# Attention context products in 32 pieces a pair of heads, values and context moved twice a batch, loop back edges with a prefetch hint

## The chip, the cores and the metric

The kernel runs on one core of one Trainium2 chip. The metric is the device time of one execution in microseconds, the median of several runs. TensorE multiplies matrices, VectorE and ScalarE work elementwise and read TensorE's results from PSUM, GpSimd works elementwise on SBUF, and SyncE issues the DMAs. Each engine runs its own instruction stream, and the streams are held together by semaphores.

## What is computed

A transformer layer on 16 batches of 512 tokens, 256 features, 16 heads of 16 features, with adaptive layer norms around it: attention with relative position terms, then a mixture of 32 experts. The change lies in the attention; cut to that part, the reference is:

```python
b, t, c = x.shape                      # 16, 512, 256
scale = 1.0 / jnp.sqrt(jnp.asarray(D_K * SCALE_FACTOR, x.dtype))
Q = _heads(x @ Wq.T + bq)              # heads: 16 of 16 features
K = _heads(x @ Wk.T + bk)
V = _heads(x @ Wv.T + bv)
rel = jnp.arange(t)[None, :] - jnp.arange(t)[:, None]
rel_pos = jnp.clip(rel + ATT_SPAN, 0, 2 * ATT_SPAN - 1)
p2c_pos = jnp.clip(-rel + ATT_SPAN, 0, 2 * ATT_SPAN - 1)
scores = jnp.einsum('bhqd,bhkd->bhqk', Q, K) * scale
c2p = jnp.einsum('bhqd,shd->bhqs', Q, pos_key) * scale
c2p = jnp.take_along_axis(c2p, rel_pos[None, None, :, :], axis=-1)
p2c = jnp.einsum('bhkd,shd->bhks', K, pos_query) * scale
p2c = jnp.take_along_axis(p2c, p2c_pos[None, None, :, :], axis=-1)
scores = scores + c2p + jnp.swapaxes(p2c, -1, -2)
probs = jax.nn.softmax(scores, axis=-1)
ctx = jnp.einsum('bhqk,bhkd->bhqd', probs, V)
```

## The kernel before

Five stages run one after the other: a setup, the projections (which leave queries and keys in `stack` and the values in `vals`, both in HBM), the attention (lines 575 to 938), a stage that normalises the context and does the output projection and the router, and the experts.

**The attention's loop.** Each engine has its own loop over the 16 batches (`Fori(0, TURNS)`), with one batch written out in the body: 16 heads of 4 query blocks of 128 rows, 64 steps, numbered k. The 8 pairs of heads share value tiles. An engine's stream is in a fixed order, and nothing is reordered by a planner. In step k:

- *score* (L880 to L899): TensorE computes the scores of tile t = k + 6 (128 queries by 512 keys) in PSUM bank `b_S[t % 2]`: one or two products of `st` (L890, L892), and two or three transposes of `PS`, the sheared position table, added on top (L896). It waits for the bias of tile t - 2.
- *turn* (L901 to L907): four transposes of 128x128 of the exponentials of tile tr = k + 4, into `b_T`. It waits for the exponentials of tr and for ScalarE's copy of tile tr - 2.
- *generate* (L868 to L878), in two of four steps: half of the position tables of a head five ahead, into `b_C` and `b_P`.
- *context* (L926 to L938): for head n = k // 4 and key block kb = k % 4, one matmul of the values (128 keys by 32 or 17 columns) with the transposed probabilities `probsT` (128 keys by 512 queries), float32, added up over kb in `b_X[pair % 2]`, rows 0 to 31 for the even head and 32 to 48 for the odd one. For the even head the 32 columns take 15 of the odd head's along, and those rows are not used. At kb = 0 it waits for ScalarE's copy of the head's last block (L928), and at the first step of a pair for VectorE's copy of the pair before last (L932) and for the values (L933).

VectorE adds the other sheared table `CS` to the scores and finds the row's extreme (*bias*, L838; its mask and minimum come out as `negmax`), copies `b_C` to `genC` (L827), and at the end of each pair copies the context out of PSUM to `cx` (L864), after `summed` and after the earlier store of this buffer has ended. ScalarE computes the exponentials (L794), copies `b_P` to `genP` (L787) and `b_T` to `probsT` (L802). GpSimd fixes a corner of each generated table (L767, L772).

SyncE issues, per head: the load of a later head's `st` (L658), six loads that bring the tables back sheared from the HBM scratch, three heads ahead of use (L689, L695), and two writes of generated tables (L675), each of which first waits for GpSimd. In every second head it also waits for `paired`, stores the finished pair's context in two DMAs (L703), and loads the values of the pair after next (L665), 68 KB.

`cx` and `val` are double buffers by pairs. GpSimd clears `cx` once at the stage's start (L754, L755), and VectorE waits for that before its first copy (`zeroed`, L845).

## Time and profile before

| | us |
|---|---|
| median of 3 runs (6096.3 to 6109.4) | 6108.85 |
| profiled execution, its own time | 6109.98 |
| its span, first to last instruction | 6108.2 |

| engine | busy us | share of span |
|---|---|---|
| TensorE products | 5579.7 | 91% |
| TensorE weight loads | 3857.1 | 63% |
| VectorE | 2847.1 | 47% |
| ScalarE | 2624.6 | 43% |
| GpSimd | 1647.3 | 27% |

The attention takes the span from about 634 us to 3320 us. In the rows, PE is TensorE's products, PEld its weight loads, DVE VectorE, ACT ScalarE, POOL GpSimd, SPq the queue that SyncE issues DMAs from. A row of a timeline gives start, duration, engine, line, operation, the tile written and the tiles read, and the shape; "x4" means four instructions merged into one row, whose duration runs from the first start to the last end; in brackets stands idle time ahead of it and what ended it. Products on TensorE are pipelined: one starts before the last has ended, and the recorded durations overlap. So distances between starts tell what a product costs. Idle time of an engine that is not the bottleneck costs nothing. "issue" is idle time in which the engine waited for nothing that the profile shows.

### The profile page before, as it was taken

The numbers are of one execution on the slowest core, as the hardware profiler recorded it, in microseconds if no ns is written. First come the engines' busy times: TensorE is split into PE (matmuls) and PEld (weight loads), VectorE is DVE, ScalarE is ACT, GpSimd is POOL, SyncE is SP. The second block draws the span as 40 slices with busy tenths as digits, with TensorE's granted clock in tenths as the row PEclk, the third lists the DMA queues.
The fourth block names the chain that finished last, engine by engine and source line by source line (L and its number), as shares of the span: only waits on it lengthen the run. The fifth ranks groups of instructions, "written<-read, shape, count | busy, mean of one in ns | idle before, by whom it ended". The sixth has DMA issues, their size and how long they took to land. (4 is left out here: it accounts for less than half of the span.)

```text
span 6108.2 us, 99141 instructions
## 1 busy us (share of the span) xinstructions
PE 5579.7 (91%) x28129; PEld 3857.1 (63%) x28129; DVE 2847.1 (47%) x5633; ACT 2624.6 (43%) x4228; POOL 1647.3 (27%) x1446
## 2 busy tenths in 40 slices
PE   5553999999999999999997778999999999999999
PEld 3443555555555555555554666888888888888888
DVE  3432444444444444444443674545554555555555
ACT  0111555555555555555554113434343434344434
POOL 0002333333333333333332122222222222222222
PEclk7776999999999999999998668999999999999999
DMA  4445888888888888888886333333333333333333
GB/s 123 158 169 180 238 237 243 240 240 239 242 240 241 244 240 243 239 242 240 242 242 198 115 110 129 107 120 108 119 104 122 104 124 105 124 107 121 106 121 109
DMA packets 789700, 1065.24 MB, mean 174 GB/s; under 512 B 59070, under 2 KB 642655, under 8 KB 789178
## 3 DMA queue, kind: packets, MB, share of 16 engines
q1 hardware_dynamic: 789130, 1060.61, 56.3%
q8 instruction: 148, 2.42, 0.2%
q14 instruction: 246, 2.02, 0.1%
q10 hardware_dynamic: 176, 0.20, 0.0%
HBM read 680.17 MB, written 380.42 MB: 174 GB/s over the span
## 5 line engine op out<-in xcount | busy, mean ns | idle before, releaser
L838 DVE CUSTOM_DVE_ANT_0 at_scores<-at_bS,at_CS 128x512 f32<-128x512 f32 x1030 | 711.5, 692 | 1485.3 <-PE at_bS L896 1440.4
L794 ACT ACTIVATE at_probs<-at_scores,at_negmax 128x512 f32<-128x512 f32 x1030 | 743.4, 722 | 1229.4 <-DVE at_negmax L838 1225.2
L937 PE MATMUL at_bX<-at_probsT,at_val 128*32 128x512 f32 (+1 forms) x2048 | 1066.5, 602 | 0.0
L1398 POOL TENSOR_TENSOR ex_wlo<-ex_raw,ex_whi 128x768 fp32r<-128x768 f32 x266 | 493.2, 1855 | 1693.5 <-ACT ex_whi L1425 1693.5
L1441 ACT ACTIVATE ex_hidhi<-ex_hid 128x512 fp32r<-128x512 f32 x528 | 333.9, 632 | 1072.1 <-DVE ex_hid L1462 1029.6
L1456 DVE SCALAR_TENSOR_TENSOR ex_gated<-ex_pu,ex_raw,ex_silu 128x512 f32<-128x512 f32 x528 | 396.6, 751 | 721.8 <-ACT ex_silu L1437 547.9
L767 POOL TENSOR_TENSOR at_tri_val<-at_tri,at_genC 128x384 f32<-128x384 f32 x260 | 216.2, 832 | 1739.4 <-DVE at_genC L827 1739.2
L1502 PE MATMUL ex_po<-ex_whi,ex_hidhi 128*128 128x256 f32 x2112 | 610.4, 289 | 24.6 <-DVE ex_hidlo L1465 22.2
L905 PE MATMUL at_bT<-at_ident,at_probs 128*128 128x128 f32 x4112 | 619.9, 273 | 3.6 <-ACT at_probsT L802 3.6
L802 ACT ACTIVATE at_probsT<-at_bT 128x512 f32<-128x512 f32 x1028 | 599.1, 583 | 0.0
L1502 PE MATMUL ex_po<-ex_wlo,ex_hidhi 128*128 128x256 f32 x2112 | 598.8, 284 | 0.0
L1502 PE MATMUL ex_po<-ex_whi,ex_hidlo 128*128 128x256 f32 x2112 | 598.7, 283 | 0.0
L1465 DVE TENSOR_TENSOR ex_hidlo<-ex_hid,ex_hidhi 128x512 fp32r<-128x512 f32 x528 | 372.9, 706 | 410.2 <-ACT ex_hidhi L1441 410.2
L890 PEld LDWEIGHTS at_bS<-at_st 64*128 64x128 f32 x772 | 141.8, 184 | 661.9 <-DVE at_negmax L838 413.6
L896 PE MATMUL at_bS<-at_ident,at_PS 128*128 128x128 f32 x2575 | 509.6, 296 | 0.0
L905 PEld LDWEIGHTS at_bT<-at_ident,at_probs 128*128 128x128 f32 x4112 | 483.3, 141 | 5.5 <-ACT at_probs L794 5.0
L1502 PEld LDWEIGHTS ex_po<-ex_whi,ex_hidhi 128*128 128x128 f32 x2112 | 403.5, 191 | 99.3 <-issue 59.6
L1462 DVE TENSOR_TENSOR ex_hid<-ex_gated,ex_share 128x512 f32<-128x512 f32 x528 | 448.4, 849 | 18.2
L1502 PEld LDWEIGHTS ex_po<-ex_wlo,ex_hidhi 128*128 128x128 f32 x2112 | 404.6, 192 | 15.5
L1502 PEld LDWEIGHTS ex_po<-ex_whi,ex_hidlo 128*128 128x128 f32 x2112 | 405.6, 192 | 0.0
L1489 PE MATMUL ex_pg<-ex_hhi,ex_whi 128*128 (+1 forms) x1060 | 337.8, 399 | 52.8 <-issue 35.0
L896 PEld LDWEIGHTS at_bS<-at_ident,at_PS 128*128 128x128 f32 x2575 | 264.2, 141 | 181.3 <-issue 111.8
(194 smaller groups left out, 8984.8 us busy)
## 6 DMA issues: line engine op xcount, KB each, us to landing
ex_share<-wT SPq DMA_DIRECT2D x267, 512.0 KB, 4.3
scrC<-at_genC SPq DMA_DIRECT2D x260, 512.0 KB, 4.4
scrP<-at_genP SPq DMA_DIRECT2D x260, 512.0 KB, 4.4
ex_raw<-in_wexp SPq DMA_DIRECT2D x267, 385.0 KB, 3.1
at_CS<-scrC SPq DMA_DIRECT2D x518, 160.0 KB, 3.5
at_PS<-scrP SPq DMA_DIRECT2D x518, 160.0 KB, 3.9
at_CS<-scrC SPq DMA_DIRECT2D x259, 256.0 KB, 4.4
at_PS<-scrP SPq DMA_DIRECT2D x259, 256.0 KB, 4.3
```

The source lines that it names most:

```text
L794: nc.scalar.activation(probs[t % 2][:, :], scores[t % 2][:, :], ACT.Exp, bias=negmax[:, qb:qb + 1], scale=-1.0).then_inc(exped, 1)
L802: nc.scalar.activation(probsT[n % 2][:, :, qb * P:(qb + 1) * P], b_T[tr % 2][:, :] .rearrange("p (k q) -> p k q", q=P), ACT.Copy).then_inc ...
L838: nc.vector.tensor_tensor_reduce(out=scores[t % 2][:, :], in0=b_S[t % 2][:, :], in1=CS[n % NB][:, qb, :], scale=-SCALE, scalar=BIG, op0=AL ...
L896: mm = nc.tensor.matmul(b_S[t % 2][:, kb * P:(kb + 1) * P], PS[n % NB][:, kb, q], ident[:, :], start=False, stop=True, is_transpose=True, ...
L905: mm = nc.tensor.transpose(b_T[tr % 2][:, kb * P:(kb + 1) * P], probs[tr % 2][:, kb * P:(kb + 1) * P], ident[:, :])
L937: nc.tensor.matmul(b_X[u][32 * h:32 * h + rows, :], val[u][:, kb, DKS * h:DKS * h + rows], probsT[h][:, kb, :], start=kb == 0, stop=kb == ...
L1398: nc.gpsimd.tensor_tensor(w_lo[j][:, :], raw[j][:, 0:WCOLS], w_hi[j][:, :].bitcast(F32), ALU.subtract).then_inc(w_split, 1)
L1456: nc.vector.scalar_tensor_tensor(out=gated[h][:, :], in0=p_u[h][:, :], scalar=raw[j][:, WCOLS + 1:WCOLS + 2], in1=silu[h][:, :], op0=ALU.a ...
L1462: nc.vector.tensor_tensor(hid[h][:, :], gated[h][:, :], share[j][:, h * T:(h + 1) * T], ALU.mult).then_inc(steps, 1)
L1465: nc.vector.tensor_tensor(hid_lo[h][:, :], hid[h][:, :], hid_hi[h][:, :].bitcast(F32), ALU.subtract).then_inc(split, 1)
L1489: mm = nc.tensor.matmul(bank[:, :], w[j][:, c0 + c * I:c0 + (c + 1) * I], x[:, bass.ds(blk % 2 * PAR + h * DC + c, 1), :].squeeze(1), star ...
L1502: mm = nc.tensor.matmul(o, x[h][:, s], w[j][:, w0], start=False, stop=True, skip_group_check=True)
```

## The change

Three edits, all in the attention.

**Context products.** The one matmul of 512 columns of a step becomes four of 128 columns. Piece qb takes the queries of block qb and writes to PSUM rows 32 qb and up, at columns 0 to 127 for the even head and 128 to 255 for the odd one; so a pair has 32 pieces where it had 8 products. Only the last piece of a step raises `summed`. VectorE's copy out takes 128 rows by 256 columns in place of 49 rows by 512.

**Values and context twice a batch.** `val[u]` and `cx[u]` hold four pairs each. The values are loaded in one DMA for four pairs (after head 3 for the second half of this batch, after head 11 for the first half of the next), and the context of four pairs is stored in four DMAs, one for each query block, in runs of 512 bytes. TensorE waits for the values, and VectorE for the stores, at the first pair of a half only.

```diff
@@ -591,7 +591,7 @@
 
         st = [sb(f"at_st{u}", [P, 2, T], F32R) for u in range(SLOTS // 2)]
         tab = sb("at_tab", [P, PAIRS, 2, S], F32R)
-        val = [sb(f"at_val{u}", [P, TT, 2 * DKS]) for u in range(2)]
+        val = [sb(f"at_val{u}", [P, PAIRS // 2, TT, 2 * DKS]) for u in range(2)]
         genC = [sb(f"at_genC{i}", [P, TT, S]) for i in range(NB)]
         genP = [sb(f"at_genP{i}", [P, TT, S]) for i in range(NB)]
         CS = [sb(f"at_CS{i}", [P, TT, T]) for i in range(NB)]
@@ -600,7 +600,7 @@
         probs = [sb(f"at_probs{i}", [P, T]) for i in range(2)]
         probsT = [sb(f"at_probsT{i}", [P, TT, T]) for i in range(2)]
         negmax = sb("at_negmax", [P, TT])
-        cx = [sb(f"at_cx{u}", [32 + DKS, T]) for u in range(2)]
+        cx = [sb(f"at_cx{u}", [P, H // 2, P]) for u in range(2)]
         b_C, b_P = ps("at_bC"), ps("at_bP")
         b_S = [ps(f"at_bS{i}") for i in range(2)]
         b_T = [ps(f"at_bT{i}") for i in range(2)]
@@ -621,8 +621,12 @@
 
         settled = sem("at_settled")
         PIECES = 3
-        STORES = 2
+        STORES = TT
         block = ctx.enter_context(nc.Block())
+
+        def turns(eng):
+
+            return nc.Fori(0, TURNS, engines=[eng.engine], hint_back_edge=True)
 
         def rows_of(n, count=64):
 
@@ -659,11 +663,11 @@
                              d["stack"][bass.ds((it * H + n) % (B * H), 1)].squeeze(0).rearrange("z r t -> r z t"))\
                     .then_inc(head_in[n % SLOTS], 16)
 
-            def load_vals(b, pair):
-
-                u = pair % 2
-                sp.dma_start(val[u][:, :, :].rearrange("p t e -> p (t e)"),
-                             d["vals"][bass.ds(b, 1)].squeeze(0)[:, pair % PAIRS]).then_inc(val_in[u], 16)
+            def load_vals(b, u):
+
+                sp.dma_start(val[u][:, :, :, :].rearrange("p g t e -> p g (t e)"),
+                             d["vals"][bass.ds(b, 1)].squeeze(0)[:, u * PAIRS // 2:(u + 1) * PAIRS // 2])\
+                    .then_inc(val_in[u], 16)
 
             def write(it, n):
 
@@ -697,11 +701,11 @@
                                          [[PITCH - 1, P], [3 * P * PITCH - P, 2], [1, EDGE]]))\
                         .then_inc(sheared[k][i], 16)
 
-            def store(b, pair):
-                u = pair % 2
-                for j in range(2):
-                    sp.dma_start(d["ctxd"][bass.ds(b * H + 2 * pair + j, 1)].squeeze(0),
-                                 cx[u][32 * j:32 * j + DKS, :]).then_inc(ctx_out[u], 16)
+            def store(b, u):
+                for qb in range(TT):
+                    sp.dma_start(d["ctxd"][bass.ds(b * H + u * H // 2, H // 2), :, qb * P:(qb + 1) * P]
+                                 .rearrange("h r q -> r h q"),
+                                 cx[u][32 * qb:32 * qb + DKS, :, :]).then_inc(ctx_out[u], 16)
 
             for n in range(LOAD):
                 load_head(0, n)
@@ -711,28 +715,25 @@
                 write(0, n)
             for n in range(SHEAR):
                 shear(0, n)
-            with sp.Fori(0, TURNS) as it:
+            with turns(sp) as it:
                 for n in range(H):
 
                     sp.wait_ge(scored, at(it * TILES + TT * (n + 1)))
                     load_head(it, n + LOAD)
                     shear(it, n + SHEAR)
                     write(it, n + AHEAD)
-                    if n % 2:
-
-
-                        pair = n // 2
-                        sp.wait_ge(paired, at(it * PAIRS + pair))
-                        if pair:
-                            store(it, pair - 1)
-                        else:
-                            store((it + TURNS - 1) % TURNS, PAIRS - 1)
-                        if pair:
-                            load_vals((it + (pair + 1) // PAIRS) % TURNS, pair + 1)
-                        else:
-                            load_vals(it, 1)
+                    if n == 3:
+
+
+                        sp.wait_ge(paired, at(it * PAIRS))
+                        store((it + TURNS - 1) % TURNS, 1)
+                        load_vals(it, 1)
+                    if n == 11:
+                        sp.wait_ge(paired, at(it * PAIRS + PAIRS // 2))
+                        store(it, 0)
+                        load_vals((it + 1) % TURNS, 0)
             sp.wait_ge(paired, at(TURNS * PAIRS))
-            store(TURNS - 1, PAIRS - 1)
+            store(TURNS - 1, 1)
             for n in range(SLOTS):
                 sp.wait_ge(head_in[n], dma_at(use(TURNS, n, SLOTS) + (n < LOAD)))
             for n in range(NB):
@@ -740,8 +741,8 @@
                     sp.wait_ge(sheared[k][n], dma_at(PIECES * (use(TURNS, n, NB) + (n < SHEAR))))
                     sp.wait_ge(written[k][n], dma_at(use(TURNS, n, NB) + (n < AHEAD)))
             for u in range(2):
-                sp.wait_ge(val_in[u], dma_at(TURNS * PAIRS // 2 + 1 - u))
-                sp.wait_ge(ctx_out[u], dma_at(STORES * (TURNS * PAIRS // 2 + u)))
+                sp.wait_ge(val_in[u], dma_at(TURNS + 1 - u))
+                sp.wait_ge(ctx_out[u], dma_at(STORES * (TURNS + u)))
 
         @block.gpsimd
         def _(pool):
@@ -751,8 +752,8 @@
             for cs in range(NB):
                 nc.gpsimd.memset(CS[cs][:, :, :], 0.0)
                 nc.gpsimd.memset(PS[cs][:, :, :], 0.0)
-            nc.gpsimd.memset(cx[0][:, :], 0.0)
-            nc.gpsimd.memset(cx[1][:, :], 0.0).then_inc(zeroed, 1)
+            nc.gpsimd.memset(cx[0][:, :, :], 0.0)
+            nc.gpsimd.memset(cx[1][:, :, :], 0.0).then_inc(zeroed, 1)
             pool.wait_ge(consts, 16 * 2)
 
             def fix(it, n):
@@ -774,7 +775,7 @@
 
             for n in range(AHEAD):
                 fix(0, n)
-            with pool.Fori(0, TURNS) as it:
+            with turns(pool) as it:
                 for n in range(H):
                     fix(it, n + AHEAD)
 
@@ -811,7 +812,7 @@
                     p_copy(*before[t])
                 if t >= 2:
                     copy(0, t - 2)
-            with act.Fori(0, TURNS) as it:
+            with turns(act) as it:
                 for k, t, tr, g, half in steps():
                     exp(it, t)
                     if half is not None:
@@ -850,7 +851,7 @@
                 bias(0, t)
                 if t in before:
                     c_copy(*before[t])
-            with dve.Fori(0, TURNS) as it:
+            with turns(dve) as it:
                 for k, t, tr, g, half in steps():
                     bias(it, t)
                     if half is not None:
@@ -858,10 +859,12 @@
                     if k % (2 * TT) == 2 * TT - 1:
 
                         pair = k // (2 * TT)
-                        u = pair % 2
+                        u, g = pair // (PAIRS // 2), pair % (PAIRS // 2)
                         dve.wait_ge(summed, at(it * TILES + k + 1))
-                        dve.wait_ge(ctx_out[u], dma_at(STORES * (it * (PAIRS // 2) + pair // 2 + u)))
-                        nc.vector.tensor_copy(cx[u][:, :], b_X[u][0:32 + DKS, :]).then_inc(paired, 1)
+                        if g == 0:
+                            dve.wait_ge(ctx_out[u], dma_at(STORES * (it + u)))
+                        nc.vector.tensor_copy(cx[u][:, 2 * g:2 * g + 2, :], b_X[pair % 2][:, 0:2 * P]
+                                              .rearrange("p (h q) -> p h q", h=2)).then_inc(paired, 1)
 
         @block.tensor
         def _(pe):
@@ -917,7 +920,7 @@
                     generate(*before[t])
                 if t >= 2:
                     turn(0, t - 2)
-            with pe.Fori(0, TURNS) as it:
+            with turns(pe) as it:
                 for k, t, tr, g, half in steps():
                     score(it, t)
                     turn(it, tr)
@@ -927,15 +930,20 @@
                     if kb == 0:
                         pe.wait_ge(copied, at(it * TILES + k + TT))
                     pair = n // 2
-                    u = pair % 2
+                    u, g = pair // (PAIRS // 2), pair % (PAIRS // 2)
                     if k % (2 * TT) == 0:
                         pe.wait_ge(paired, at(it * PAIRS + pair - 1))
-                        pe.wait_ge(val_in[u], dma_at(it * (PAIRS // 2) + pair // 2 + 1))
+                        if g == 0:
+                            pe.wait_ge(val_in[u], dma_at(it + 1))
 
                     h = n % 2
                     rows = DKS if h else 32
-                    nc.tensor.matmul(b_X[u][32 * h:32 * h + rows, :], val[u][:, kb, DKS * h:DKS * h + rows],
-                                     probsT[h][:, kb, :], start=kb == 0, stop=kb == TT - 1).then_inc(summed, 1)
+                    for qb in range(TT):
+                        mm = nc.tensor.matmul(b_X[pair % 2][32 * qb:32 * qb + rows, h * P:(h + 1) * P],
+                                              val[u][:, g, kb, DKS * h:DKS * h + rows],
+                                              probsT[h][:, kb, qb * P:(qb + 1) * P],
+                                              start=kb == 0, stop=kb == TT - 1)
+                    mm.then_inc(summed, 1)
 
 
 def build_post(nc, d):
```

## Rows read from the trace of the kernel before

**Rows 1.** Busy time by stretch; ends: granted clock, DMA share, GB/s.

```profile
634.00:3320.00 2686.00, 2671.93 (x12535) 1381.95 (x12535) 1140.89 (x2687) 1480.31 (x2559) 921.89 (x1020) 1.00 0.82 240
...
1989.50:2000.00 10.50, 10.50 (x51) 5.46 (x50) 4.14 (x10) 5.89 (x11) 3.65 (x6) 1.00 0.95 265
```

**Rows 2.** Waits from 634 to 3320 us: total us, times, longest.

```profile
PE at_bS L890 <- issue: 9.2, 9, 1.6
...
DVE at_scores L838 <- PE at_bS L896: 1418.7, 992, 3.5
...
ACT at_probs L794 <- DVE at_negmax L838: 1206.8, 1004, 4.9
...
SPq L675 <- POOL at_genP L772: 317.3, 240, 1.4
```

**Rows 3.** Timeline of TensorE over a head, weight loads last.

```profile
1990.85 1.03 PE L937 MATMUL at_bX<-at_probsT,at_val 128*17 128x512 f32 x2
...
2000.71 0.60 PE L905 MATMUL at_bT<-at_ident,at_probs 128*128 128x128 f32 x4
2001.24 1.04 PE L937 MATMUL at_bX<-at_probsT,at_val 128*32 128x512 f32 x2
2002.22 0.44 PE L890 MATMUL at_bS<-at_st 64*128 64x384 f32 x1
...
2011.68 1.03 PE L937 MATMUL at_bX<-at_probsT,at_val 128*17 128x512 f32 x2
2012.64 0.44 PE L890 MATMUL at_bS<-at_st 64*128 64x384 f32 x1
...
2001.24 0.14 PEld L937 LDWEIGHTS at_bX<-at_probsT,at_val 128*32 128x32 f32 x2 [0.17 <-issue]
...
2001.24 0.11 PEld L937 LDWEIGHTS at_bX<-at_probsT,at_val 128*32 128x32 f32 x1 [0.17 <-issue]
```

**Rows 4.** Groups of instructions by shape, 634 to 3320: busy us, mean ns.

```profile
L905 PE MATMUL at_bT<-at_ident,at_probs 128*128 128x128 f32 x4092 | 614.5, 273 | 3.6 <-ACT at_probsT L802 3.6
...
L937 PE MATMUL at_bX<-at_probsT,at_val 128*32 128x512 f32 x1024 | 537.8, 607 | 0.0
...
L905 PEld LDWEIGHTS at_bT<-at_ident,at_probs 128*128 128x128 f32 x4092 | 479.2, 141 | 5.0 <-ACT at_probs L794 5.0
...
L864 DVE COPY at_cx<-at_bX 49x512 f32<-49x512 f32 x127 | 86.7, 683 | 74.3 <-PE at_bX L937 74.3
```

**Rows 5.** Timeline of ScalarE and VectorE beside the first step of rows 3.

```profile
2000.15 0.58 ACT L802 ACTIVATE at_probsT<-at_bT 128x512 f32<-128x512 f32 x1
...
2001.10 0.69 DVE L838 CUSTOM_DVE_ANT_0 at_scores<-at_bS,at_CS 128x512 f32<-128x512 f32 x1 [0.30 <-PE at_bS L896]
```

**Rows 6.** DMA from 634 to 3320; then stores and values, min/median/max.

```profile
q1 hardware_dynamic: 608012, 640.74, 81.4%
...
at_PS<-scrP SPq DMA_DIRECT2D x510, 160.0 KB, 3.9
...
L703 SPq DMA_DIRECT2D ctxd<-at_cx x258: 239/287/642, 645.7 to 3321.5; - x129
...
DMA to landing us min/median/max: 4.5/5.9/12.1
```

**Rows 7.** The clearing of one context buffer at the stage's start, ns.

```profile
L755 POOL MEMSET at_cx<- x1: 517/517/517, 590.3 to 590.3; 49x512 f32 x1
```

**Rows 8.** Timeline around a back edge, and the same product seven batches later.

```profile
1982.30 0.69 DVE L838 CUSTOM_DVE_ANT_0 at_scores<-at_bS,at_CS 128x512 f32<-128x512 f32 x1 [3.48 <-PE at_bS L896]
...
1979.07 0.38 PE L890 MATMUL at_bS<-at_st 64*128 64x256 f32 x1 [1.09 <-issue]
...
1979.50 0.55 PE L896 MATMUL at_bS<-at_ident,at_PS 128*128 128x128 f32 x3
...
1980.41 1.05 PE L937 MATMUL at_bX<-at_probsT,at_val 128*32 128x512 f32 x2
...
3155.02 0.62 PE L937 MATMUL at_bX<-at_probsT,at_val 128*32 128x512 f32 x1
```

## The prediction

> **What bounds the kernel now.** I read the page first, where TensorE is the only engine over half busy, then the busy time by stretch, to see which stage the diff touches and what it is short of. The attention stage runs from 634 to 3320 us, 2686 of the 6108.2 us span; in it TensorE is busy 2671.9 us, VectorE 1141, ScalarE 1480, GpSimd 922, and the DMA engines 82% of the time [rows 1]. TensorE's granted clock there is 1.00, the 2.4 GHz level, so no time lies in the clock. TensorE is idle 2686 - 2671.9 = 14 us in all, and the largest entry in its list of waits is 9.2 us [rows 1, 2]: none of the four semaphore waits ahead of a step's work ends late, and the other engines wait for TensorE (VectorE 1419 us for scores, ScalarE 1207 us behind VectorE) [rows 2]. So in this stage a nanosecond taken off TensorE's stream is a nanosecond of the kernel, until the next limit: DMA, at 0.82 x 2686 = 2203 us of engine time.
>
> The order of matmuls over one head (four steps) then tells what a step is made of [rows 3]: score, turn, in two steps of four also generate, and last the two products of L937. A head takes 2011.68 - 2001.24 = 10.44 us, the one before 10.39 (it starts at 1990.85): 2.60 us a step [rows 3].
>
> **Part 1, the context products.** Each context matmul is two instructions on the engine, 2048 in 1024 steps; one of 32 columns lasts 607 ns [rows 4]. Durations overlap, so starts are what counts. Four transposes of 128 columns last 0.60 us together and 0.27 one, hence they start (0.60 - 0.27) / 3 = 0.11 us apart [rows 3, 4]. The two 512-column products last 1.04 together and 0.61 one: 0.43 to 0.44 apart, four times 0.11 [rows 3, 4]. The next group starts 2002.22 - 2001.24 = 0.98 us after the first product (2012.64 - 2011.68 = 0.96 for the 17-column ones) [rows 3]. So of 0.98 us, 0.87 is two streams of 0.43 to 0.44, and 0.10 goes at the two ends. That a change of the array's shape costs about 0.10 is seen beside it: from the last transpose (start 2000.71 + 3 x 0.11 = 2001.04) to the first context product is 0.20 us instead of 0.11 [rows 3].
>
> After the change one step has four pieces of 128 columns, each again two instructions, eight in place of two. What they cost has no row: a piece's 32 weight columns go to another quarter of the array than its neighbour's, and nowhere in the trace do two neighbouring products do that. Bounds from the rows:
> - No overlap: 8 x 0.11 + 0.10 = 0.98 us. The same columns in smaller portions; nothing won or lost, if the weights of a piece load beside the stream before it, as those of the transposes do (a load lasts 141 ns and products still start 0.11 apart [rows 3, 4]).
> - Four quarters side by side: two rounds, 2 x 0.11 + 0.03 + 0.10 = 0.35 us, where 0.03 is the lead of the first 32-column weights (two loads busy 0.14, one 0.11 [rows 3, 4]).
> - Neighbours overlap only: the instructions are started in their order, and the second of a piece must follow its first in the same quarter (that is the 0.44 seen now). The next piece's first can start as soon as this one's second has started, since it uses other columns and other PSUM partitions. Each piece then adds one slot of 0.11 in place of two: 5 x 0.11 + 0.03 + 0.10 = 0.68, with the unrounded 0.109 about 0.67 us.
>
> I take the third. It needs only what rows show, starting in order and one product a quarter at a time, plus one thing that they don't show, that quarters run independently; the 0.10 paid on entering and leaving these 32-column products [rows 3] says that the array is already set up differently for them than for the 128-column ones. Gain 0.31 us a step, x 1024 = 317 us.
>
> The Trainium skill bears on this. "TensorEngine Tiling (Array Packing)", Key Properties, says that different tiles can load weights and multiply in parallel; "TensorE: Matmul & The Clock Gate", Part 3, adds that packed matmuls start some 4 ns apart, which would be the second bound, 0.35 us. The same Part 3 speaks against the change: it says that a weight load overlaps running matmuls only where the row group differs, and here all four pieces use all 128 rows, so each piece would wait for its weights. No row of this trace decides between them.
>
> More instructions: 12 more a step on TensorE (6 loads, 6 products), none elsewhere. The whole stage has 12535 products in 2686 us [rows 1]; loads are issued 0.03 us apart where nothing holds them [rows 3], so 16 instructions need at most 0.48 us of issue, under 0.67.
>
> **What becomes late next.** ScalarE's copy that the first context product of a head waits for ends at 2000.15 + 0.58 = 2000.73, and the product starts at 2001.24: 0.51 us to spare [rows 3, 5]. One context group lies between, so 0.31 goes off it and 0.20 is left. With the full overlap 0.63 goes and 0.12 us is lost once a head, 31 us in all. Scores and turns have margins of over 2 us: VectorE's bias of a step starts at 2001.10, ends at 2001.79, and the score that needs it is two steps on [rows 5]. Per head ScalarE is busy 1480 / 256 = 5.8 us, VectorE 4.5, GpSimd 3.6, all under 9.2.
>
> DMA: 2203 us of engine time over 2686 - 339 = 2347 us is a share of 0.94. The shears are issued three heads ahead and land in 4 us [rows 6], so bursts are absorbed, and stretches of 0.95 stand in the trace with TensorE fully busy [rows 1]. I cost it at nothing, with up to 80 us above if packets get slower.
>
> **Part 2, values twice a batch.** Per batch 8 loads and 16 stores become 2 and 8: SyncE issues 14 DMAs fewer, at 0.24 to 0.64 us for a store [rows 6]. The five issues of heads 3 and 11 now stand together ahead of the next head's load and shears, and hold these up by at most 5 x 0.64 = 3.2 us (2 stores and a load stood there on every other head). SyncE has the room: it waited 317 us for GpSimd's tables alone [rows 2], and shears are used two heads later, so this costs nothing. The new loads are asked for 23 steps before use; now one lands in 5.9 us, 12.1 at most [rows 6], and four times the bytes (272 KB at 240 GB/s, 1.1 us) change nothing. VectorE's wait for stored context, ahead of its copy, has the next steps' biases queued behind it, and these feed ScalarE; but it is for stores issued 20 and more steps earlier. Stores now go in portions of 512 bytes instead of 2 KB: 17408 packets in place of 4352. At the mean 57 ns of a packet (81.4% of 16 x 2686 us over 608012) [rows 6] that is at most 13056 x 57 ns / 16 = 47 us of the 483 us that the DMA engines are free; no time in the forecast. VectorE's copy shrinks from 512 to 256 columns, 683 ns [rows 4] to some 0.4 over 128 copies, beside TensorE's next score; nothing.
>
> GpSimd clears two buffers of twice the columns at the stage's start, 0.52 us each now, and VectorE's first copy waits for just this [rows 7]: at twice the size up to 2 x 0.52, +1 us.
>
> **Part 3, the back edge.** At 1979 TensorE is idle 1.09 us for nothing that the trace shows, and VectorE 3.48 us: the scores it waits for were complete at 1979.50 + 0.55 = 1980.05, its bias starts at 1982.30 [rows 8]. How much of it is time of the kernel: the first context product of a batch starts at 1980.41, that of seven batches later at 3155.02 [rows 3, 8]: 1174.6 us, against 7 x 16 heads of 10.415 = 1166.5. So 8.1 / 7 = 1.2 us an edge there; the early edges are longer (TensorE's longest such wait is 1.6 [rows 2]), I take 22 us for all. The armed prefetch should take nearly all of it: between 0 and -22, I take -22, since after the speed-up a stall of VectorE would otherwise cost more, not less. "Runtime: NRT & Kernel Launch", Instruction fetch mechanics, says that a taken branch to a page not held must be fetched first; the rows above agree.
>
> **The sum**, against the profiled execution, 6109.98 us (1.8 outside its span, and 1.1 above the median of 6108.85, so one base serves): -317 - 22 + 1 = -338, **5772 us**. Its own range, 5730 to 5860: a better start of pieces below, slower DMA packets or a slot of 0.13 a piece (weights in line) above.
>
> **The rivals.**
> - *Four quarters at once.* 0.63 us x 1024 = 645 off, but DMA would have 2203 us of work in 2041: it ends at DMA's floor, so 483 us off for the stage, 5625 us. Against it: starts in order within a piece's pair. Chance 0.07.
> - *Pieces one after the other, weights hidden.* 0.98 as now; only the back edge counts: 6110 - 21 = 6089, between 6080 and 6120. For it: neighbouring products of the trace start one stream length apart, never less [rows 3]. Chance 0.20.
> - *Slower: each change of quarter stops the stream.* It takes the place of the overlap: three changes a step, at the 0.10 us that a change of shape costs [rows 3], give +0.30 us, x 1024 = 307, less 21: 6396 us. If only the 0.03 of weights shows each time it is +92 - 21, 6181; if the whole tail of a product (0.27 - 0.11 = 0.16) shows, 6580 (the rule on row groups in the Trainium skill's "TensorE: Matmul & The Clock Gate", Part 3, would end there). It decides from 0.01 us a change, where it eats the back edge's gain. Chance 0.20.
>
> **How the numbers follow.** The forecast has 0.53. A measurement of this kernel can tell about 0.2% from no change, 12 us. Faster: 0.53 + 0.07 and 0.14 of the serial case (its 6089 is 0.3% below) = 0.74; same: the other 0.06; slower: 0.20. The range from 5620 to 6120 takes in the first three cases, 0.8.
>
> **What would show it.** The changed profile should have a context group of eight products that takes 0.67 us from its first start to the next group's; a head of 9.2 us; a DMA share of about 0.94 in the stage, GB/s near 275; no idle of VectorE over 3 us at the start of a batch; TensorE still without waits. If starts stay 0.11 apart through all eight, the serial case holds; if they leave gaps at each new quarter, the slower one; if TensorE waits for sheared tiles, DMA is the bound. The experts' stage from 3400 on shouldn't move.

## The result: slower, and the profile after

The changed kernel takes 6237.88 us (median of 4 runs, 6226.99 to 6287.37), the kernel before 6105.85 on the same chip: a ratio of 1.0235, 95% interval 1.0197 to 1.0273. The forecast was 5772 us, 5.5% faster; it is 2.4% slower. That it is slower is beyond the noise; whether by more than 2% the interval leaves open.

The busy time by stretch of the changed kernel, with [rows 1] to compare: first the attention stage but for its end (it now runs to about 3450), then four stretches of it. The columns are TensorE, its weight loads, VectorE, ScalarE and GpSimd, each with its number of instructions, then granted clock, DMA share and GB/s.

```profile
634.00:3440.00 2806.00, 2532.76 (x18630) 1717.43 (x18630) 1108.58 (x2680) 1499.96 (x2554) 927.89 (x1024) 0.77 0.79 229
...
1060.00:1080.00 20.00, 19.64 (x183) 13.43 (x181) 10.25 (x27) 14.38 (x25) 9.88 (x11) 1.00 0.90 257
...
1112.00:1118.00 6.00, 3.81 (x38) 2.48 (x35) 2.10 (x6) 3.40 (x6) 2.90 (x4) 1.00 0.07 21
1126.50:1138.00 11.50, 9.10 (x51) 5.72 (x50) 3.21 (x7) 4.10 (x7) 3.62 (x4) 0.50 0.89 249
1170.00:1200.00 30.00, 30.00 (x160) 20.13 (x161) 9.11 (x22) 13.43 (x23) 9.00 (x10) 0.50 0.85 245
```

TensorE's busy time fell from 2672 to 2533 us, but its idle time rose from 14 to over 270, and the granted clock fell from 1.00 to 0.77. Since the clock has two levels, 0.77 means that 2 x (1 - 0.77) = 46% of the stage ran at 1.2 GHz. In the stretch from 1170 to 1200 TensorE is busy all the time and still at the half clock.

The timeline of TensorE after, two context groups (they answer to the first products of [rows 3]):

```profile
2001.47 0.43 PE L942 MATMUL at_bX<-at_probsT,at_val 128*32 128x128 f32 x8
2001.83 0.32 PE L893 MATMUL at_bS<-at_st 64*128 64x128 f32 x1
...
2002.69 0.60 PE L908 MATMUL at_bT<-at_ident,at_probs 128*128 128x128 f32 x4
2003.22 0.42 PE L942 MATMUL at_bX<-at_probsT,at_val 128*32 128x128 f32 x8
2003.58 0.38 PE L893 MATMUL at_bS<-at_st 64*128 64x256 f32 x1
```

Eight products take 0.36 us from the first start to the next group's, where two took 0.98. That is the bound for four quarters side by side, not the 0.68 that I took. One step is here 2003.22 - 2001.47 = 1.75 us.

Then the same groups over four steps, first at the full, then at the half clock:

```profile
1066.05 0.41 PE L942 MATMUL at_bX<-at_probsT,at_val 128*17 128x128 f32 x8
...
1072.07 0.42 PE L942 MATMUL at_bX<-at_probsT,at_val 128*32 128x128 f32 x8 [0.28 <-ACT at_probsT L803]
1074.32 0.43 PE L942 MATMUL at_bX<-at_probsT,at_val 128*32 128x128 f32 x8
...
1183.82 0.65 PE L942 MATMUL at_bX<-at_probsT,at_val 128*32 128x128 f32 x8
...
1197.71 0.63 PE L942 MATMUL at_bX<-at_probsT,at_val 128*17 128x128 f32 x8
```

1074.32 - 1066.05 = 8.27 us a head, 2.07 a step, 0.53 less than before; 1197.71 - 1183.82 = 13.89 a head, 3.47 a step. The old kernel's 2.60 lies between, and the mix of the two, with the waits, is above it. What the clock costs can be estimated from these rows: 46% of 2806 us are 1290 us, room for 370 steps of 3.47 us, and each of them is 1.40 us longer than at the full clock. That makes 520 us, against 273 us of idle time.

The waits of TensorE in the stage ([rows 2] had 9.2 us as the longest entry: total, times, longest), and SyncE's two longest:

```profile
PE at_bC L879 <- DMA at_st<-stack: 150.8, 25, 10.2
PE at_bS L895 <- DMA at_PS<-scrP: 96.4, 67, 3.0
PE at_bX L942 <- ACT at_probsT L803: 12.5, 61, 0.3
...
SPq L687 <- DMA scrC<-at_genC: 325.8, 132, 4.6
SPq L693 <- DMA scrC<-at_genC: 195.4, 70, 4.1
```

And the place where the 10 us come from, SyncE's queue around the first half's stores, with the product that waits for it:

```profile
1106.52 10.81 SPq L706 DMA_DIRECT2D ctxd<-at_cx  x4
1117.57 2.79 SPq L668 DMA_DIRECT2D at_val<-vals  x1
1120.65 0.33 SPq L662 DMA_DIRECT2D at_st<-stack  x1
...
1125.94 0.79 PE L879 MATMUL at_bC<-at_tab,at_st 64*128 64x256 f32 x2 [10.05 <-DMA at_st<-stack]
```

Four stores hold the queue for 10.81 us and the values behind them for 2.79; before, two stores and a load took 1.6. In 1112 to 1118 the DMA share is 0.07, one engine of 16, at 21 GB/s. The head's load comes only at 1120.65, TensorE stands still for 10.05 us, and behind that the clock is at 0.50. VectorE's copies and the values, which a half now loads at once, are not late: TensorE's waits have no entry for either.

### The profile page after: what moved, and what is told of

Its sections match the earlier page's. It is cut to its first block and busy times, and to the rows that moved or that the text cites. A ratio compares the mean times of both kernels' runs of the same rounds, so it can differ in the third digit from the quotient of the medians.

```text
span 6230.3 us, 110551 instructions
## 1 busy us (share of the span) xinstructions
PE 5430.9 (87%) x34273; PEld 4189.3 (67%) x34273; DVE 2810.8 (45%) x5633; ACT 2648.8 (43%) x4228; POOL 1652.3 (27%) x1446
## 5 line engine op out<-in xcount | busy, mean ns | idle before, releaser
L908 PE MATMUL at_bT<-at_ident,at_probs 128*128 128x128 f32 x4112 | 766.6, 319 | 0.0
L908 PEld LDWEIGHTS at_bT<-at_ident,at_probs 128*128 128x128 f32 x4112 | 614.0, 169 | 0.4 <-issue 0.4
L899 PE MATMUL at_bS<-at_ident,at_PS 128*128 128x128 f32 x2575 | 611.0, 344 | 0.0
L942 PE MATMUL at_bX<-at_probsT,at_val 128*32 128x128 f32 (+1 forms) x8192 | 501.9, 324 | 20.3 <-ACT at_probsT L803 12.5
L895 PE MATMUL at_bS<-at_st 48*128 48x512 f32 (+3 forms) x1030 | 420.9, 409 | 111.1 <-DMA at_PS<-scrP 110.9
L828 DVE COPY at_genC<-at_bC 128x512 f32<-128x512 f32 x522 | 360.8, 691 | 284.9 <-PE at_bC L879 261.1
L879 PE MATMUL at_bC<-at_tab,at_st 64*128 64x256 f32 x1044 | 311.9, 385 | 189.9 <-DMA at_st<-stack 183.4
L899 PEld LDWEIGHTS at_bS<-at_ident,at_PS 128*128 128x128 f32 x2575 | 311.7, 163 | 224.6 <-issue 176.0
```

The source lines that it names most:

```text
L895: nc.tensor.matmul(b_S[t % 2][:, qb * P:T], st[u][right, 0, q], st[u][right, 1, qb * P:T], start=qb == 0, stop=True, skip_group_check=True)
L899: mm = nc.tensor.matmul(b_S[t % 2][:, kb * P:(kb + 1) * P], PS[n % NB][:, kb, q], ident[:, :], start=False, stop=True, is_transpose=True, ...
L908: mm = nc.tensor.transpose(b_T[tr % 2][:, kb * P:(kb + 1) * P], probs[tr % 2][:, kb * P:(kb + 1) * P], ident[:, :])
L942: mm = nc.tensor.matmul(b_X[pair % 2][32 * qb:32 * qb + rows, h * P:(h + 1) * P], val[u][:, g, kb, DKS * h:DKS * h + rows], probsT[h][:, k ...
```

## The experiments

I had two theories of the slowness: A, the stores, which keep one DMA engine and SyncE busy; B, the pace, since TensorE's step at the full clock (2.02 to 2.07 us) is shorter than what DMA needs (2203 us / 1024 = 2.15 [rows 1]). Each run is compared with runs of the kernel before on the same chip, so ratios and not medians are to be set side by side. The stretches of the stage that are shown (640 to 3100, say) leave out its end, and in some runs it ends earlier than in others.

### The stores in 16 rows and 1

```diff
-                    sp.dma_start(d["ctxd"][bass.ds(b * H + u * H // 2, H // 2), :, qb * P:(qb + 1) * P]
-                                 .rearrange("h r q -> r h q"),
-                                 cx[u][32 * qb:32 * qb + DKS, :, :]).then_inc(ctx_out[u], 16)
+                    for r0, r1 in ((0, DK), (DK, DKS)):
+                        sp.dma_start(d["ctxd"][bass.ds(b * H + u * H // 2, H // 2), r0:r1, qb * P:(qb + 1) * P]
+                                     .rearrange("h r q -> r h q"),
+                                     cx[u][32 * qb + r0:32 * qb + r1, :, :]).then_inc(ctx_out[u], 16)
```

> The changed kernel, with each context store cut in two: rows 0 to 15 of a query block (16 rows) and row 16 alone; nothing else. Theory A (stores): in the changed kernel the four stores of 17 rows hold SyncE's queue for 10.8 us twice a batch, with DMA at a share of 0.07, one engine of 16; tables and heads then come late, TensorE stands still for up to 10 us and falls to the half clock. A expects the 16-row stores to spread over the engines: a store issue under 0.7 us, no wait of TensorE for at_st, granted clock over 0.95 in the attention, a step of 2.15 to 2.25 us, 5640 to 5750 us in all. Theory B (pace): the four-way products make a step of 2.03 us at the full clock, DMA needs 2.15, so TensorE runs into waits and the half clock whatever the stores do. B expects the clock to stay below 0.85 and 6100 to 6230 us.

Measured: 6109.87 us, ratio 0.9973 (0.9943 to 1.0003), against 1.0235 for the changed kernel. A store issue has a median of 0.69 us, where it had 2.9. The busy time by stretch of this kernel, the stage and then three stretches in a row:

```profile
640.00:3100.00 2460.00, 2384.91 (x17323) 1617.25 (x17321) 1030.08 (x2492) 1392.44 (x2372) 858.08 (x948) 0.77 0.85 242
1056.00:1116.00 60.00, 58.97 (x541) 40.15 (x539) 31.81 (x78) 42.37 (x73) 25.39 (x28) 1.00 0.87 243
1118.00:1208.00 90.00, 90.00 (x475) 60.56 (x475) 28.69 (x69) 38.70 (x65) 25.09 (x28) 0.50 0.77 213
1210.00:1286.00 76.00, 74.61 (x685) 51.01 (x684) 39.97 (x99) 54.03 (x94) 32.63 (x36) 1.00 0.89 253
```

Between the second and the third lies one stall, of 1.49 us, and its waits in the stage are few:

```profile
PE at_bS L896 <- DMA at_PS<-scrP: 49.1, 36, 3.5
PE at_bX L943 <- ACT at_probsT L804: 11.4, 59, 0.3
PE at_bC L880 <- DMA at_st<-stack: 3.9, 4, 2.2
...
1117.40 0.68 PE L896 MATMUL at_bS<-at_st 48*128 48x512 f32 x1 [1.49 <-DMA at_PS<-scrP]
```

So A is right in its mechanism: of the 151 us of waits for heads 3.9 are left, and 2.6% of the time went with them. Its time (5640 to 5750) and its clock are missed. The clock stayed at 0.77 and the time lies in B's range. For 90 us after a stall of 1.5, TensorE is busy 90.00 of 90 us at 1.2 GHz, with DMA at 0.77: nothing makes it wait, it is only slow.

### The stores' cost by itself, in the old kernel

```diff
+                    if n in (3, 11):
+                        for qb in range(TT):
+                            sp.dma_start(d["extra"][n // 8, :, :, qb * P:(qb + 1) * P].rearrange("h r q -> r h q"),
+                                         extra[32 * qb:32 * qb + DKS, :, :]).then_inc(extra_out, 16)
```

> The kernel before with, in heads 3 and 11, four more stores of the changed kernel's shape (17 rows, 8 runs of 512 bytes each) from a tile of zeros to HBM that nobody reads; the products are the old ones, a step of 2.60 us. Theory A (stores): SyncE is held 10 to 12 us twice a batch here too, the head loads behind it come late by about that much, TensorE waits some us each time and drops its clock for a while: 6150 to 6300 us. Theory B (pace): a step of 2.60 leaves SyncE room to catch up, and without the faster products nothing is lost: within 15 us of the kernel before.

Measured: 6584.79 us, ratio 1.0777 (1.0715 to 1.0838). SyncE's queue, and what TensorE waits for in the stage:

```profile
1165.96 9.73 SPq L725 DMA_DIRECT2D extra<-at_extra  x4
1175.97 3.15 SPq L705 DMA_DIRECT2D ctxd<-at_cx  x2
...
PE at_bX L945 <- DMA at_val<-vals: 273.8, 31, 9.0
```

On this chip the kernel before takes 6131.98, so the stores cost 453 us (the 478 in the next expectation comes from another chip's time). That is more than A had expected, and by another wait: not the heads but a pair's values come late, 31 times by 8.8 us on the mean. Behind each such stall the clock is at the half level for a while, but with the old products for 24 us at most. Then the same added stores cut in 16 rows and 1, with no other difference:

> e3_extra_stores with each added store of 17 rows cut into 16 rows and 1: the same bytes in the same 512-byte runs to the same place, twice as many DMAs. Theory A (a DMA of 17 rows runs on one engine of 16): the 478 us that the added stores cost fall to under 30, 6115 to 6160 us here. Rival: the packets of 512 bytes or SyncE's issue time are what costs, then it stays above 6400 us.

Measured: 6140.58 us, ratio 1.0039 (1.0021 to 1.0057). The same bytes in the same runs of 512 cost 0.4% where they cost 7.8%. Neither the size of the packets nor the number of DMAs (twice as many here) is what costs, but that a store of 17 rows has 136 packets. The old stores have 17 rows too, but only one packet a row, and their issues last 0.24 to 0.64 us [rows 6]. The Trainium skill, "DMA: Bandwidth & Descriptors", under "How many engines (k)", says that a DMA is split over the largest number of engines up to 16 that divides the size of the slowest dimension on both of its sides: 17 gives one. This pair of runs and the share of 0.07 agree.

### Part 1 alone

The pieces with the copy that goes with them, in the kernel before: values and context still once a pair, the context in four stores of 17 rows and two runs each, no hint.

```diff
-                for j in range(2):
-                    sp.dma_start(d["ctxd"][bass.ds(b * H + 2 * pair + j, 1)].squeeze(0),
-                                 cx[u][32 * j:32 * j + DKS, :]).then_inc(ctx_out[u], 16)
+                for qb in range(TT):
+                    sp.dma_start(d["ctxd"][bass.ds(b * H + 2 * pair, 2), :, qb * P:(qb + 1) * P]
+                                 .rearrange("h r q -> r h q"),
+                                 cx[u][32 * qb:32 * qb + DKS, :, :]).then_inc(ctx_out[u], 16)
```

> The kernel before with the four-piece products and the copy that goes with them, nothing else: values loaded once a pair, context stored once a pair in four stores of 17 rows with two runs of 512 bytes each, no hint. Theory A (stores): a pair's stores hold SyncE for some 3 us instead of 10.8, which it can make up; TensorE doesn't wait for at_st, the clock stays over 0.9, 5680 to 5800 us. Theory B (pace): TensorE runs ahead of DMA as in the changed kernel, clock 0.75 to 0.85, 6100 to 6250 us.

Measured: 6393.54 us, ratio 1.0446 (1.0423 to 1.0468), slower than the whole change. Its stage and its longest waits:

```profile
640.00:3500.00 2860.00, 2673.49 (x18407) 1812.38 (x18400) 1097.88 (x2647) 1487.28 (x2522) 912.85 (x1008) 0.72 0.76 223
...
PE at_bX L940 <- DMA at_val<-vals: 133.2, 57, 5.8
PE at_bS L892 <- issue: 45.4, 15, 4.3
```

A was wrong here: smaller bursts are not harmless, since the pair's values land late behind them. B missed too: the clock (0.72) is a little below its range and the time above it. So this run doesn't show the pieces by themselves: its stores also have 17 rows, now with 34 packets each. The pieces with the old values and stores cut in 16 rows and 1 were not run. The second row is the back edges: 15 of them, 3.0 us each, where the old products had made 9.2 us in all [rows 2].

### The hint

```diff
+        def turns(eng):
+
+            return nc.Fori(0, TURNS, engines=[eng.engine], hint_back_edge=True)
...
-            with pe.Fori(0, TURNS) as it:
+            with turns(pe) as it:
```

The same for the other four engines. In the kernel before:

> The kernel before, with the back-edge hint on all five engines' attention loops and nothing else. My step in the prediction: 22 us of 6110 go (1.2 to 1.6 us an edge), 6080 to 6095 us, and VectorE's idle of 3.5 us at a batch's start falls under 1.7. Rival: TensorE has caught up within the batch anyway, or the hint costs as much as it brings: 6100 to 6110 us.

Measured: 6118.05 us, ratio 0.9972 (0.9962 to 0.9983), which is 17 us, near the 22 of my step; the absolute range that I wrote belongs to the first chip's times. VectorE's list of waits has no idle for no shown reason left, where it had 42.9 us over 13 edges; the longest idle is 3.1 us, so the 1.7 that I named was not reached. And without the hint in the kernel with split stores:

> e1_split without the back-edge hint. In the kernel before the hint was worth 17 us. With the faster products an edge stalls TensorE 1 to 2 us with the same risk of a half-clock stretch as a stall on DMA: 60 to 200 us slower than e1_split. Rival: stalls are so many that 15 more add only themselves, 15 to 30 us.

Measured: 6137.80 us, ratio 1.0028 (0.9996 to 1.0059), against 0.9973 with it. That is 0.55%, 34 us, but the intervals overlap, so that the hint is worth more after the change is not shown. The 34 us lie outside both ranges, 60 to 200 and 15 to 30, close to the rival's. Its waits have 38.8 us at the edges, 14 times.

### Useless work that makes the kernel faster

If TensorE is slow because it outruns DMA and then sits at the half clock, more work should help. Two ways of adding the same time to a step of the split-store kernel:

```diff
-                for kb in range(TT):
+                for kb in tuple(range(TT)) * 2:
                     mm = nc.tensor.transpose(b_T[tr % 2][:, kb * P:(kb + 1) * P],
```

> The split-store kernel (e1_split) with the four transposes of each turn issued twice into the same place: 0.44 us more of TensorE a step at the full clock, all of it transposes. In e1_split TensorE stands still only 75 us in the attention, yet is at the half clock for 1287 of 2696 us, in stretches of 75 to 106 us that begin after a stall of 0.9 to 1.5 us. Theory C (kind of work): what brings the clock back is long product streams, which the pieces took away; then transposes don't help, half-clock stretches stay tens of us long, clock under 0.85, 6250 to 6700 us. Theory D (stalls only): TensorE falls to the half clock because it outruns DMA (2.02 against 2.15 us a step); at 2.46 us a step it doesn't stall, clock over 0.95, 5960 to 6000 us.

```diff
+                    nc.tensor.matmul(b_X[pair % 2][0:rows, 2 * P:4 * P], val[u][:, g, kb, DKS * h:DKS * h + rows],
+                                     probsT[h][:, kb, 0:2 * P], start=False, stop=True, skip_group_check=True)
                     for qb in range(TT):
```

> e1_split with one more context product a step, of 256 columns, into PSUM columns that nobody reads: 0.43 us more of TensorE a step at the full clock, the same time as in e5_turns_twice, but a stream of products. Theories C and D both: no stalls at 2.46 us a step, clock over 0.95, 5960 to 6000 us, faster than the kernel before although it does more. If the clock stays under 0.85 here, both are wrong and the four quarters running side by side are themselves what lowers it.

Measured: 5951.93 us, ratio 0.9715 (0.9698 to 0.9731), and 5956.00 us, ratio 0.9718 (0.9696 to 0.9740). Both stages, in this order:

```profile
640.00:3100.00 2460.00, 2439.49 (x22207) 1817.55 (x22207) 1095.86 (x2619) 1453.67 (x2495) 907.35 (x1000) 0.99 0.88 255
```

```profile
640.00:3100.00 2460.00, 2431.97 (x20285) 1604.37 (x20287) 1086.80 (x2629) 1452.77 (x2505) 907.15 (x1002) 0.99 0.88 256
```

Theory C, that transposes don't help, falls: they do as well as products. Both times are a few us below D's range. With 0.44 us more in each step the clock is at 0.99, and the kernel is 2.6% faster than with nothing added.

The first expectation has picked the long stretches. The trace of e1_split has 27 at the half clock in the stage, from 3 to 106 us and 46 us on the mean.

### Two pieces of 256 columns

```diff
-                    for qb in range(TT):
-                        mm = nc.tensor.matmul(b_X[pair % 2][32 * qb:32 * qb + rows, h * P:(h + 1) * P],
+                    for qb in range(2):
+                        mm = nc.tensor.matmul(b_X[pair % 2][32 * qb:32 * qb + rows, h * 2 * P:(h + 1) * 2 * P],
...
-                                              probsT[h][:, kb, qb * P:(qb + 1) * P],
+                                              probsT[h][:, kb, qb * 2 * P:(qb + 1) * 2 * P],
```

> e1_split with two pieces of 256 columns in place of four of 128 (two quarters of the array side by side), the copy and the stores to match. A context group takes 2 x 0.21 + 0.13 = 0.56 us, a step 2.22 us at the full clock, just over DMA's 2.15. Theory C: more time in products than e1_split and fewer stalls, clock 0.9 to 1.0, 5720 to 5900 us. Theory D: DMA at a share of 0.96 still lets stalls through, each followed by tens of us at half clock: 5950 to 6100 us.

Measured: 5863.14 us, ratio 0.9580 (0.9551 to 0.9609). Clock 0.94 and DMA share 0.92 from 640 to 3000. The time lies in C's range and below D's; since the two runs before had already taken C's cause away, what holds is its "fewer stalls" at best, and D's "each followed by tens of us" does not. A group takes 0.54 us, where 0.56 was worked out (a timeline of this kernel):

```profile
2001.00 0.61 PE L943 MATMUL at_bX<-at_probsT,at_val 128*17 128x256 f32 x4
2001.54 0.50 PE L896 MATMUL at_bS<-at_st 48*128 48x512 f32 x1
```

### The bursts taken apart

```diff
-                    if n == 3:
+                    if n == 1:
                         sp.wait_ge(paired, at(it * PAIRS))
-                        store((it + TURNS - 1) % TURNS, 1)
                         load_vals(it, 1)
...
+                    if n - 2 in {0: (0,), 2: (1,)}:
+                        store((it + TURNS - 1) % TURNS, 1, {0: (0,), 2: (1,)}[n - 2])
```

> e7_two_pieces with its burst taken apart: the values of a half are loaded after heads 1 and 9, and the four stores of a half go two after head 2, two after head 4 (and 10, 12), instead of five DMAs in a row after heads 3 and 11. In e7 that burst holds SyncE 5 us, and TensorE's longer stalls on at_PS come every 77 us, half a batch. Theory E (burst): these stalls go, the half clock with them (259 us of the stage there), 5740 to 5820 us. Rival F (DMA's throughput): at 2.22 us a step the tables come late anyway, so nothing changes: 5845 to 5885 us.

> e1_split (four pieces) with the burst taken apart in the same way, two stores after each of heads 2 to 5 and 10 to 13, values after 1 and 9. Theory E: if bursts cause its stalls, the clock rises over 0.9 and it takes 5650 to 5800 us, the fastest of all. Rival F: with 2.02 us a step at the full clock TensorE catches up with DMA (2.15) and stalls without any burst; the clock stays near 0.76 in the stage: 6050 to 6130 us.

Measured: two pieces 5813.91 us, ratio 0.9492 (0.9474 to 0.9510); four pieces 5956.11 us, ratio 0.9731 (0.9694 to 0.9768), where e1_split had 0.9973. The four executions of the last kernel spread widely, from 5937.60 to 6027.18 us. The stage with two pieces and with four:

```profile
640.00:3000.00 2360.00, 2297.09 (x14356) 1416.25 (x14356) 1125.64 (x2645) 1463.99 (x2520) 912.17 (x1007) 0.96 0.93 268
```

```profile
640.00:3000.00 2360.00, 2297.86 (x17538) 1561.76 (x17537) 1040.52 (x2522) 1404.48 (x2403) 869.80 (x961) 0.81 0.89 256
```

With two pieces the time is in E's range, 0.9% less than with the burst, but the half clock did not go: the stage still has 216 us of it, where e7_two_pieces has 289. With four, both theories missed the time: the burst was worth 2.4%, but the clock is at 0.81 all the same. TensorE is busy the same 2297 us in both, and with four pieces gets less done in them.

### Four pieces at the pace of two

What stayed open was whether four quarters at once lower the clock by themselves.

```diff
-                for kb in range(TT):
+                for kb in (0, 1) + tuple(range(TT)):
                     mm = nc.tensor.transpose(b_T[tr % 2][:, kb * P:(kb + 1) * P],
```

> e10_four_pieces_spread with two of each turn's four transposes issued twice: 0.22 us more a step, so 2.24 us at the full clock, the pace of e9_two_pieces_spread (2.22). Theory G (pace): e10 is slow because its shorter steps run into DMA and then recover the clock late; at e9's pace it does as e9 does: 5810 to 5870 us, clock in the stage over 0.93. Theory H (four quarters at once lower the clock by themselves): the clock stays under 0.88 and it takes 5950 to 6100 us.

Measured: 5823.33 us, ratio 0.9511 (0.9491 to 0.9530), the same as two pieces within the intervals. Its stage and waits:

```profile
640.00:3000.00 2360.00, 2282.13 (x20485) 1638.06 (x20483) 1111.60 (x2656) 1470.02 (x2531) 916.57 (x1011) 0.98 0.92 269
...
PE at_bS L896 <- DMA at_PS<-scrP: 75.8, 114, 2.3
```

Theory G holds, H falls: the same four pieces run at a clock of 0.98 when a step has 0.22 us more in it. But the kernel without the added transposes waits less, not more (from 640 to 3000):

```profile
PE at_bS L896 <- DMA at_PS<-scrP: 34.2, 37, 1.8
```

So theory D's "stalls only" doesn't explain the low clock. Stalls of over 1 us are about as many in both, 22 without the added work and 19 with it, and the longest is the longer one with it, 2.3 us against 1.8. What differs is how long the half clock lasts behind one. Here is such a stretch and what follows it, first in the kernel without the added transposes, then in the kernel with them; ahead of it lies a stall of 1.18 us in the one and of 1.24 in the other:

```profile
1604.00:1732.00 128.00, 128.00 (x676) 85.93 (x675) 40.44 (x97) 55.51 (x93) 35.29 (x39) 0.50 0.76 210
1734.00:1754.00 20.00, 19.75 (x183) 13.47 (x180) 11.09 (x27) 14.19 (x26) 7.26 (x8) 1.00 0.90 247
```

```profile
1631.50:1641.00 9.50, 9.50 (x55) 6.67 (x55) 2.14 (x6) 3.89 (x7) 3.62 (x4) 0.50 0.91 268
1642.00:1662.00 20.00, 20.00 (x185) 14.32 (x184) 10.13 (x24) 13.18 (x23) 7.28 (x8) 1.00 0.92 271
```

After a like stall the clock is back after 10 us in the one kernel and after 130 in the other, and TensorE is busy all that time in both. From 640 to 3000, the half-clock stretches last 36 us on the mean without the added transposes and 8 with them, never more than 10.2. (That is one profiled execution of each, but the clock over the whole execution divides them in every run: 0.85 to 0.86 without, 0.93 with.) They are short also in the two kernels with 0.44 us of useless work, 10.2 us at most, and after stalls of 9 us with the old products, 24 at most. So it is what fills the step that decides how long TensorE stays at the half clock, not how long the stall was. Length of step alone doesn't say it all: the two wide pieces, at the same pace, have stretches of 19 us on the mean and up to 41. What it is in a step that brings the clock back stays open.

## Why the prediction was wrong

- *What bounds the kernel* was right: the stage was TensorE's, with DMA next at 2.15 us a step.
- *Part 1, "I take the third".* Mis-sized, in the kernel's favour: 0.36 us a group and not 0.68. I argued that a piece's second product must follow its first before the next piece can start. In the trace the eight go within 0.36 us, which leaves no room for more than two rounds of 0.11. Of the two statements that I set side by side, the Trainium skill's "TensorEngine Tiling (Array Packing)", Key Properties, was right here, that tiles load and multiply in parallel. The one on row groups in the Trainium skill's "TensorE: Matmul & The Clock Gate", Part 3, would have given the slower rival, and that rival's price didn't come: no gap at a new quarter.
- *DMA, "I cost it at nothing", and the rival "Four quarters at once" at 5625 us.* This is the step that failed most. I treated DMA's floor as a pace that TensorE would settle to. It doesn't settle: it runs ahead at 2.07 us a step, stalls for a microsecond or two, and then works at 3.47 us a step for up to 113 us. "No time lies in the clock" was read from the old kernel and carried over to the new one; there the clock costs some 520 us by the estimate above, more than the 466 us by which the forecast missed. The mechanism of that rival came true and its time didn't. Steps of 2.2 us (two pieces, or four with added transposes, both with the bursts apart) are what settles near DMA's rate, at a DMA share of 0.92 to 0.93 and a ratio of 0.95.
- *Part 2, "costs nothing".* Failed. I priced a store by the issue time of the old ones (0.24 to 0.64 us) and the packets by the time of all 16 engines. A store of 17 rows runs on one engine: the old one had 17 packets, the new one 136, and its packets are not 47 us spread over 16 engines but a burst of 11 us on one, 32 times, with all of SyncE's later issues behind it. With the stores cut, 2.6% came back; in the old kernel such stores cost 7.8%, and cut in 16 rows and 1 0.4%. The sentence that SyncE "has the room" was about sums of waits, not about a single hold of 11 us ahead of a load that is issued one head early.
- *Part 3, 22 us.* Measured 17 in the kernel before (0.28%, interval 0.17 to 0.38%): right, a little large.
- *ScalarE's margin.* I gave 31 us for the full overlap; the wait appeared, 12.5 us in 61 times.
- *The sign.* My slower rival was a stop at each new quarter. The kernel is slower for two other reasons, neither of which had a chance of its own: the range ended at 6120 us, and the result is 6238.
- *The terms at nothing.* VectorE's copy (0.43 us), GpSimd's clearing (0.95 us a buffer) and the values' landing (6.9 to 12.3 us) made no trouble in the changed kernel.

## What to carry to other kernels

When an edit makes the bounding engine faster than the next limit, its time isn't that limit: on TensorE a short stall can cost tens of microseconds at the half clock. Here filling its steps to just over the next engine's pace took most of that away. Check the granted clock of the stretch before anything else. Price a DMA by how many engines its outer dimension lets it use, and a burst of DMAs by what stands behind it in the queue. The fastest version here is two pieces of 256 columns with stores of 16 rows and 1, spread over the heads: 5813.91 us, 0.9492 of the kernel before. Four pieces at the same pace are as fast within the intervals, 0.9511.

## What the runs showed that I had not expected

- Four float32 products with 32 weight columns each run side by side: 8 instructions of 128 columns in 0.36 us, against 2 of 512 columns in 0.98.
- TensorE at 1.2 GHz for 90 us while busy 90.00 of them, after one stall of 1.49 us (e1_split); 0.22 us more work a step in the kernel with the bursts apart cuts the longest such stretch from 130 us to 10. In the kernel before, edges with a stall of up to 1.6 us left the stage's mean clock at 1.00 [rows 1, 2].
- Twice the transposes, useless and 0.44 us a step, make the kernel 2.6% faster (0.9715 against 0.9973).
- 544 packets of 512 bytes in four stores of 17 rows hold SyncE's queue for 10.81 us, with 21 GB/s moved; cut in 16 rows and 1, an issue has a median of 0.69 us and 1.21 at most.
